# A graph layer's edge loop: VectorE's comparisons and sums per tile set between its products

## The diff under test

VectorE's pair runs in another order, and two of its steps are split by tile. The sum over the vector components (one reduction of 192 elements) becomes two of 96; the one-hot rows (one comparison of two tensors, 256 elements) become two comparisons of 128 elements with a scalar operand per partition. `prod_free` is awaited ahead of the first comparison, and `prod_ready` is signalled by the last one. `wts_free` is given back by TensorE's second sum of the pair, and `len_free` by `second_map`.

```diff
-            act.sem_inc(wts_free, BP - 1)
+            act.sem_inc(wts_free, BP)
...
-            def make_hot(n, cols):
-                return nc.vector.tensor_tensor(hot[:, n], iota_f[:].unsqueeze(1).to_broadcast([P, 2, P]),
-                                               rel[:, cols].unsqueeze(2).to_broadcast([P, 2, P]), ALU.is_equal)
+            def make_hot(n, j, col):
+                return nc.vector.tensor_scalar(hot[:, n, j, :], iota_f[:], rel[:, col], None, ALU.is_equal)
...
+                def dot_sum(j):
+                    nc.vector.tensor_reduce(prod[:, n, j, 0, S:MID], dot[:, h, j].rearrange("p c u -> p u c"),
+                                            AX.X, ALU.add)
+
+                def scalars(j):
+                    return nc.vector.tensor_tensor(prod[:, n, j, :, 0:S], wts[:, n, j, :, 0:S],
+                                                   G[:, n, j, 0:S].unsqueeze(1).to_broadcast([P, 4, S]), ALU.mult)
+
                 nc.vector.tensor_tensor(dot[:, h], gv, wts[:, n, :, 1:4, S:MID], ALU.mult).then_inc(dot_done, 1)
+                take(dve, prod_free)
+                make_hot(ahead, 0, bass.ds(g * BT + (n * 2 + 2), 1))
                 op = nc.vector.tensor_tensor(prod[:, n, :, 1:4, S:MID], gv,
                                              wts[:, n, :, 0:1, S:MID].to_broadcast([P, 2, 3, V]), ALU.mult)
                 if h:
                     op.then_inc(idx_free, 1)
-                for j in range(2):
-                    op = nc.vector.tensor_tensor(prod[:, n, j, :, 0:S], wts[:, n, j, :, 0:S],
-                                                 G[:, n, j, 0:S].unsqueeze(1).to_broadcast([P, 4, S]), ALU.mult)
-                op.then_inc(g_free, 1)
                 take(dve, dot_done)
-                nc.vector.tensor_reduce(prod[:, n, :, 0, S:MID], dot[:, h].rearrange("p j c u -> p j u c"),
-                                        AX.X, ALU.add).then_inc(prod_ready, 1)
-                take(dve, prod_free)
-                make_hot((n + 1) % BP, bass.ds(g * BT + (n * 2 + 2), 2)).then_inc(wts_free, 1)
+                dot_sum(0)
+                scalars(0)
+                dot_sum(1)
+                scalars(1).then_inc(g_free, 1)
+                make_hot(ahead, 1, bass.ds(g * BT + (n * 2 + 3), 1)).then_inc(prod_ready, 1)
...
             def tile_sum(n, j, q):
-                freed = {(0, 1), (1, 1)}
                 op = nc.tensor.matmul(bank_c[:, bass.ds(q, 1), 0:FEAT].rearrange("p o f -> p (o f)"),
                                       hot[:, n, j, :], prod[:, n, j].rearrange("p c f -> p (c f)"),
                                       start=False, stop=True, skip_group_check=True)
-                if j == 0:
-                    op.then_inc(prod_free, 1)
-                elif (n, j) in freed:
-                    op.then_inc(len_free, 1)
+                op.then_inc(wts_free if j else prod_free, 1)
...
-                    second_map(s, 0)
+                    second_map(s, 0, len_free)
```

More of the change, by code:

```diff
@@ L711, in entered @@
                     dve.nop()
-            def make_hot(n, cols):
-                return nc.vector.tensor_tensor(hot[:, n], iota_f[:].unsqueeze(1).to_broadcast([P, 2, P]),
-                                               rel[:, cols].unsqueeze(2).to_broadcast([P, 2, P]), ALU.is_equal)
+            def make_hot(n, j, col):
+                return nc.vector.tensor_scalar(hot[:, n, j, :], iota_f[:], rel[:, col], None, ALU.is_equal)
             def pair(s, h, g, round_):
                 n = s * 2 + h
+                ahead = (n + 1) % BP
                 for j in range(2):
@@ L756, in between @@
                 dve.drain()
-                make_hot(0, slice(0, 2))
+                for j in range(2):
+                    make_hot(0, j, slice(j, j + 1))
                 entered(enter(), slice(TILES - 1, TILES), slice(NB, NB + 1))
             take(dve, prod_free)
-            make_hot(0, slice(0, 2)).then_inc(wts_free, 1)
+            for j in range(2):
+                make_hot(0, j, slice(j, j + 1))
             quads(dve, 0, quad, between)
```

## What the kernel has to compute

```python
weight = silu(edge_length_embedded @ W_fc1) @ W_fc2      # 192 per edge: w0 | w1 | w2 | w3
gs, gv = x1s[edge_src], x1v[edge_src]                    # 64 scalars, 32 vectors of 3
mid0a = w0 * gs * e_s
mid0b = w3 * (einsum('euc,ec->eu', gv, e_v) / SQRT3)
mid1a = w1[:, :, None] * gs[:, :, None] * e_v[:, None, :]
mid1b = w2[:, :, None] * gv * e_s[:, :, None]
agg = segment_sum(concatenate([mid0a, mid0b, mid1a, mid1b]), edge_dst) / sqrt(16)
```

## Where the time went without the edit

| what | before |
|---|---|
| time, median of 3 | 2224.18 us (2223.88 to 2232.04) |
| profiled execution, its time / span | 2225.28 / 2223.5 us |
| TensorE (PE) busy | 2125.0 us, 96% |
| ScalarE (ACT) busy | 1846.7 us, 83% |
| VectorE (DVE) busy | 1740.2 us, 78% |
| GpSimd (POOL) busy | 1598.4 us, 72% |
| DMA | 176.76 MB, mean 79 GB/s |

### Its profile

The page is one execution under the profiler, slowest core; times in us unless marked ns, Lnnn a source line. Parts: engine busy times, 40 slices in busy tenths (PEclk is TensorE's granted clock), DMA queues, the critical chain, the costliest instruction groups (busy, mean ns, idle before and its releaser), DMA issues. The chain is left out here.

```text
span 2223.5 us, 65237 instructions
## 1 busy us (share of the span) xinstructions
PE 2125.0 (96%) x9843; PEld 1471.1 (66%) x9844; DVE 1740.2 (78%) x5505; ACT 1846.7 (83%) x7079; POOL 1598.4 (72%) x1595
## 2 busy tenths in 40 slices
PE   7979999999999999999999999999999999999998
PEld 7956666666666666666666666666666766666676
DVE  8947777777777777777778877887888888888887
ACT  5868888888888888888888888888888888888886
POOL 0047777777777777777777777777777777777774
PEclk9979999999999999999999999999999999999999
DMA  5523232233333333333333333333333333333333
GB/s 179 157 68 69 68 69 69 68 69 71 71 72 73 71 74 74 74 75 75 77 75 77 78 75 76 80 77 78 80 78 80 79 79 77 81 79 80 81 82 65
DMA packets 252581, 176.76 MB, mean 79 GB/s; under 512 B 147533, under 2 KB 223030, under 8 KB 252558
## 3 DMA queue, kind: packets, MB, share of 16 engines
q0 software_dynamic: 75792, 129.45, 23.8%
q1 hardware_dynamic: 147792, 30.28, 6.9%
q10 hardware_dynamic: 28974, 16.75, 2.6%
HBM read 160.24 MB, written 16.05 MB: 79 GB/s over the span
## 5 line engine op out<-in xcount | busy, mean ns | idle before, releaser
L394 POOL DMA_INDIRECT G<-x_table,idx x1568 | 1588.5, 1013 | 533.9 <-issue 392.0
L464 ACT ACTIVATE work<-bank_b,attr 128x96 f32<-128x96 f32 x6272 | 1511.3, 392 | 322.1 <-ACTq L222 303.3
L900 PE MATMUL bank_c<-work 128*128 128x384 f32 x3136 | 1185.1, 498 | 32.4 <-PEq L222 21.4
L900 PEld LDWEIGHTS bank_c<-work 128*128 128x128 f32 x3136 | 548.7, 190 | 342.6 <-issue 161.2
L829 PEld LDWEIGHTS bank_b<-wfc,hid 128*128 128x128 f32 x3148 | 547.4, 191 | 229.7 <-issue 75.7
L829 PE MATMUL bank_b<-wfc,hid 128*128 128x192 f32 x3148 | 647.3, 329 | 17.3 <-PEq L222 16.8
L729 DVE TENSOR_TENSOR work<-work,G 128x256 f32<-128x256 f32 x1568 | 595.1, 421 | 0.0
L723 DVE TENSOR_TENSOR dot<-G,work 128x192 f32<-128x192 f32 x784 | 280.4, 358 | 373.5 <-DVEq L222 324.9
L714 DVE TENSOR_TENSOR work<-iota_f,rel 128x256 f32<-128x256 f32 x785 | 329.2, 419 | 26.8 <-DVEq L222 24.1
L733 DVE TENSOR_REDUCE work<-dot 128x64 f32<-128x192 f32 x784 | 287.6, 367 | 0.0
L724 DVE TENSOR_TENSOR work<-G,work 128x192 f32<-128x192 f32 x784 | 277.1, 353 | 0.0
(11 more groups left out here) (88 smaller groups left out, 549.1 us busy)
## 6 DMA issues: line engine op xcount, KB each, us to landing
G<-x_table,idx POOLq DMA_INDIRECT x1568
lens<-in_len_T SPq DMA_DIRECT2D x396, 20.0 KB
xin<-in_x SPq DMA_DIRECT2D x14, 560.0 KB, 5.1
x_table<-nodes SPq DMA_DIRECT2D x14, 560.0 KB, 3.3
xw<-in_x ACTq DMA_DIRECT2D x98, 80.0 KB
out<-outs ACTq DMA_DIRECT2D x97, 80.0 KB
idx<-in_src_q SPq DMA_DIRECT2D x396, 2.0 KB
attr<-in_attr_q SPq DMA_DIRECT2D x394, 8.0 KB
```

Source lines behind the costliest of these rows:

```text
L394: pool.indirect_dma_start(out=G[:, n, j, :], out_offset=None, in_=x1, in_offset=bass.IndirectOffsetOnAxis(ap=idx[:, s, h * 2 + j:h * 2 + j ...
L464: op = nc.scalar.activation(wts[:, r, j, c, :], bank_b[h][:, col:col + MID], ACT.Copy, scale=attr[:, s, 2 * h + j, c:c + 1])
L900: op = nc.tensor.matmul(bank_c[:, bass.ds(q, 1), 0:FEAT].rearrange("p o f -> p (o f)"), hot[:, n, j, :], prod[:, n, j].rearrange("p c f -> ...
```

## A guess before measuring

The prediction took GpSimd's gathers to bound the earlier stretch, with TensorE near its limit in the later one and VectorE off both limits. 2224 us minus 12 for shorter gathers, plus 4 for later-stretch losses, gave 2216 us, range 2175 to 2252.

## Timing with the edit

The edit cost 1.5% of the run time.

The changed kernel took 2258.98 us (median of 4, 2256.52 to 2259.4) against 2224.03 us (median of 4, 2221.01 to 2232.04): ratio 1.0151, 95% interval 1.0132 to 1.017. It is 35 us slower; the time lies above the predicted range.

A forecast was written before the change was run, and what follows sets the result against it.

The forecast's parts named there:

- The step that failed: GpSimd's gathers: two-input work per pair falls by roughly a fifth, taking 0.01 us from the average gather, 16 us over 1568.
- the 12 us of gain in its sum: Whole loop: 16 us given back by shorter gathers, less in the later stretch where TensorE is nearly full; entered as minus 12.
- some 4 us for it and the late announcement together: Later stretch: products announced after the last comparison and the buffer wait ahead of the products lose some us; entered as plus 4.
- VectorE's added time: VectorE's pair: split comparisons and sum add 0.15 to 0.3 us, 120 to 240 us over 784 pairs, mostly fitting free time.
- That two products in a row matter little: Gathers starting during VectorE's products: they wait for the product in progress; a second product following it seems to matter little.
- the 0.2 us named as the most that a gather waits: A gather starting while a VectorE product runs waits for that product, up to about 0.2 us.
- The way to the other side: Scalar comparisons add 0.01 us per gather, VectorE delays TensorE 0.1 us per window: 2250 us; slower by over 0.5% 0.29.

## Looking back

### Why the prediction was wrong

**What bounds the kernel.** The prediction said that GpSimd's gathers set the pace in the earlier part of the loop and TensorE comes close in the later one, with VectorE off the limit. The first part held: between 400 and 1300 us every kernel measured ran at its gathers' duration plus 0.304 or 0.305 us. VectorE, busy some 130 us more, cost next to nothing only in sum. With all the new instructions, in an order that leaves both comparisons last, and with the looser wait told of below, the kernel took 2228.3 us, as much as the kernel before (2227.6); but it issued 694 instead of 687 gathers from 400 to 1300 us and 665 instead of 674 from 1300 to 2200 us. What it lost there, with shorter gathers and more waiting by GpSimd for a buffer (71.4 us instead of 46.6), is not settled.

**The step that failed** is the one that turned VectorE's instructions into gather time. It counted the time in which two-input work runs (a comparison less, a fifth less) and expected the gathers 0.01 us shorter, which made the 12 us of gain in its sum. They became 0.008 us longer (1.021 against 1.013 us), and 0.012 us in the part where they set the pace. With both comparisons last the gathers did become shorter, 0.995 us; the prediction left the order out. What counts is not how much two-input work runs but which instruction runs when a gather starts, and in this loop that is not random: a pair of tiles starts when its gathers have landed, so over a third of the gathers in the earlier stretch of the changed kernel (247 of 680) start 0.8 to 1.2 us into a pair.

**The main cause of the measured outcome** is the place of the first comparison. Moving it, with its (loosened) wait, from the end of the pair to between the first two products, and nothing else, took the kernel from 2228.3 to 2259.2 us (profiled spans: 23 us), with the average gather going from 0.995 to 1.019 us, 1568 times: 1559.4 to 1598.3 us of GpSimd. The place is what costs: the products behind the comparison run 0.2 us later against the gathers, and of the 20.3 us of gather time added between 400 and 1300 us, 19.7 us are in gathers that start with more than 0.15 us of a product left. That link is read from the traces; no run shifted the products by anything but this comparison.

Start of the 900th and of the last gather in the profiled executions, in us:

| kernel | 900th | 1568th |
|---|---|---|
| before | 1308.6 | 2201.8 |
| new instructions, both comparisons last, looser wait | 1296.9 | 2201.6 |
| the same, first comparison moved up | 1323.0 | 2227.0 |
| the same, second sum between the last two products | 1318.8 | 2223.7 |
| the same, tight wait: the changed kernel | 1319.7 | 2236.7 |

So the new instructions gained 12 us and lost them again, the comparison's place cost 26 us before the 900th gather and nothing behind it, and the tight wait cost 13 us, nearly all of it behind the 900th gather.

With the old instructions this does not repeat. With the one two-tensor comparison among the products, the pair announced late and the early wait kept, the kernel took 2238.5 us, against 2218.7 with the early wait alone; yet it issued 690 gathers in the earlier stretch (687 before) and lost its time in the later one, where VectorE waited 120 us ahead of the comparison. The order costs there too, but not by gathers longer than before.

The Trainium skill, page "SBUF — State Buffer", section "SBUF: two separate sides", says that VectorE and GpSimd share one pair of ports under an exclusive lock, taken for a whole instruction by a VectorE operation with two SBUF inputs when the GpSimd operation reads SBUF, so that the other side waits. The gather here reads its indices from the SBUF tile `idx`. The traces agree for a product that stands alone: in the changed kernel, between 400 and 2200 us, a gather that starts with 0.35 to 0.40 us of one of the scalar products left is 0.23 us longer (median of 107), one with 0.30 to 0.35 us left 0.19 us (133), one with 0.10 to 0.15 us left 0.003 us (51), and none is longer than 1.233 us. Where products follow each other a gather can wait through more than one of them: the longest of the kernel before took 1.864 us, 0.92 us more than the shortest, and it started as the second of a pair's four adjacent products began, the last of which began 0.62 us and ended 1.05 us after the gather's start.

**The rest of the loss** is the early wait for `prod_free`. The prediction had set some 4 us for it and the late announcement together. Loosening it so that VectorE may run one pair further ahead took the changed kernel from 2259.0 to 2248.3 us (ratio to the kernel before: 1.0151 to 1.0112, which is 9 us), and gave the later part of the loop 8 gathers back (658 to 666). The late announcement, with the looser wait and both comparisons last, cost nothing (2228.3 us). The same early wait in the kernel before cost nothing either, it gained 7 us; so it hurts only together with the new order, and why is not settled. Putting the second sum between the last two products may have won back a few us: with it 2248.3 us, without it 2259.2 us, but the profiled spans were 2246.5 and 2249.6 us, so its size stays open.

**VectorE's added time** was forecast at 0.15 to 0.3 us per pair. The union of its busy time grew by 133 us, 0.17 us per pair; but where pairs follow each other without a gap, their first products are 1.94 to 1.95 us apart in the changed kernel (1707.12, 1709.07 and 1711.01 us) and 1.83 to 1.89 us before (1706.82, 1708.65 and 1710.54 us), so only some 0.1 us per pair is really taken. The forecast was too high there, and the 0.17 us, inside it, is no confirmation.

**That two products in a row matter little** was wrong in part, as was the 0.2 us named as the most that a gather waits. Of the gathers between 400 and 2200 us, 61 took 1.3 us or more in the kernel before, and none in the changed one (their shortest, median and longest, in ns, are below); with the last two products adjacent again (2259.2 us) there were 58. Separating the products did remove the longest waits. But the share of gathers of 0.97 us or more in the earlier stretch went from 35% to 43%: many small waits in place of few large ones. The line of the gathers in the changed kernel (before: 942/947/1864):

```profile
L394 POOL DMA_INDIRECT G<-x_table,idx x1557: 942/952/1233, 123.6 to 2219.9; - x195
```

**The way to the other side** that was named (comparisons holding GpSimd back, TensorE delayed at windows: 2250 us) had the right direction, and the gathers did grow by 0.008 us where it said 0.01; but its mechanism was not what happened. Gathers that start during a single comparison of the changed kernel, with no product to start within 0.25 us, took 0.945 us (28 of them). Only two comparisons in a row lengthen a gather a little: 0.961 us on average with both comparisons last (115 gathers). Scalar comparisons in the old place of the kernel before cost 6 to 8 us of it.

### What to carry to other kernels

Where one engine's instructions can hold up another's, look at which of them runs at the moment the other starts, not at their sum. A loop paced by the held engine can lock the two in phase, and then an instruction of 0.2 us put ahead of the products moves them into or out of the way of many gathers at once (here of over a third). Test a change of order and a change of instructions apart: here the instructions alone were free in sum, and the order with its early wait cost the 35 us. Read the result by stage as well, as a gain in one can hide a loss in another. And when a wait moves ahead of the work, check what the semaphore really protects: giving it one matmul later with one more credit was worth 9 to 11 us.

### What the runs showed that was not expected

- A wait put into VectorE's pair made the kernel before faster: 2218.67 against 2226.03 us, with gathers 0.996 instead of 1.013 us on average, though VectorE then idled 101.8 us in mid-pair.
- GpSimd left 0.304 or 0.305 us between gathers in the earlier stretch of every kernel measured, so that stretch's time follows the gathers' mean duration: 0.992 us gave 694 gathers, 1.006 us 687, 1.023 us 678.
- In the changed kernel the record of a scalar comparison of 128 elements is 0.28 us in some cases and 0.45 us in others, while the next instruction starts 0.19 to 0.20 us after its start in both, where it has nothing to wait for.
- A gather that starts while VectorE is idle is undisturbed in every kernel measured: 0.946 us on average in the changed kernel, with 2 of 466 above 0.97 us.
